# Cross-attention's prologue between the steps of the recurrent layer's last tail

### What is the reference?

```python
def _L0_xattn_ref(x, state, ...):            # recurrent layer (RWKV)
    xn = _ln(x, ln1_w, ln1_b); sx = _token_shift(xn, state[:, 1])
    ...                                      # r, k, v, w, g from five mixes of xn and sx
    _, outs = jax.lax.scan(step, s0, xs)     # s = k v^T + w s, over the 256 tokens
    att = ...                                # group norm of outs per head
    x = x + att * g @ Wo.T
    xn2 = _ln(x, ln2_w, ln2_b); sx2 = _token_shift(xn2, state[:, 0])
    xk = xn2 + sx2 * ffn_maa_k; xr = xn2 + sx2 * ffn_maa_r
    rr = jax.nn.sigmoid(xr @ ffn_Wr.T); kk = jnp.square(jax.nn.relu(xk @ ffn_Wk.T))
    return x + rr * (kk @ ffn_Wv.T)

def _L1_xattn_ref(hidden_states, encoder_hidden_states, mask, ...):
    x = layer_norm(hidden_states, ln1_w, ln1_b)
    q = x @ q_w + q_b; k = enc @ k_w + k_b; v = enc @ v_w + v_b     # 16 heads of 32
    attn = jax.nn.softmax(where(mask, q k^T * scale, min))
    hidden = (attn v) @ cproj_w + cproj_b + hidden_states
    y = jax.nn.gelu(layer_norm(hidden, ln2_w, ln2_b) @ fc_w + fc_b, approximate=True)
    return hidden + y @ proj_w + proj_b
```

### What was edited?

B's prologue is split into steps, and these are put between the steps of the last element's tail. The full barrier `end_a` stays ahead of B's rounds; ahead of B's first steps there is now a smaller one, `end_s`, which waits for all of A but the tail (`N_*` and `K_*`). For this the tensors that the tail uses have moved to the front of A's SBUF, and those of B's prologue to the back of B's, with a filler between. The q, k, v and output weights are loaded at slot 12 of the last round of A, where they were loaded after it. Elements 0 and 1 are both loaded ahead of the MLP weights. The steps are the functions of before.

```diff
@@ phase A's tensors: the tail's are now ahead of those of the recurrence
+        same, g2, att, sq, x1, stat2, mv2, pr2, xl, xn2, xk, xr = ...
         m1 = sb(ca, "m1", [128, EC, NG * MAA])
...
@@ round_a
                 for name, ahead, *more in SLOTS.get(slot - lag, ()):
                     do(name, ahead, *more)
+                if slot == 12 and isinstance(i, int) and i == B - 1:
+                    do("first_b", 0)
@@ phase_a
             do("x1", B - 1)
-            do("first_b", B - 1)
             do("S_end", B - 1)
             do("N", B - 1)
+            first("end_s")
             do("N_out", B - 1)
+            first("b_stat", 0)
             do("N_affine", B - 1)
             do("N_gate", B - 1)
+            first("b_norm", 0)
+            first("b_split", 0)
+            both("wo", 0)
+            first("b_turn", 0, 0)
+            first("b_turn", 0, 1)
+            first("b_cx", 0)
+            first("b_hn", 0)
+            both("wo", 1)
+            do("k_stat", B - 1)
+            first("b_need", 0)
+            first("b_k", 0, 1, 0)
+            first("b_k", 0, 1, 1)
+            do("k_norm", B - 1)
+            do("k_turn", B - 1, 0)
+            do("k_turn", B - 1, 1)
+            first("b_qk", 0, 1, 0)
+            do("k_shift", B - 1)
+            first("b_k", 0, 0, 0)
+            first("b_k", 0, 0, 1)
+            do("k_xk", B - 1)
+            do("k_xr", B - 1)
+            first("b_qk", 0, 0, 0)
+            first("b_split", 1)
+            both("fk", 0)
+            first("b_k", 0, 1, 2)
+            first("b_k", 0, 1, 3)
+            both("fk", 1)
+            first("b_stat", 1)
+            both("fr", 0)
+            first("b_norm", 1)
+            both("fr", 1)
+            both("fv", 0)
+            both("fv", 1)
+            first("b_need", 1)
+            do("save", B - 1)
...
+        s_done = [n for n in a_done if n not in (N_PE, N_ACT, N_DVE, K_PE, K_ACT, K_DVE, K_POOL)]
+
+        def end_s(eng):
+            for s in s_done:
+                eng.wait_ge(s.sem, B * s.per)
@@ phase B's tensors: those of the prologue are now behind the others and a filler
         hb = sb(cb, "hb", [128, TJ, E])
+        sb(cb, "apart", [128, 2304])
+        WQH, WQL, rows, mhalf_b, h_in, cx, cxh, cxl, mk8, bstat, bmv, bve, brstd, hn, hnl, hnh, qk = ...
@@ the first steps of the sync engine, ACT and POOL
+        def pool_first(pool):
+            end_s(pool)
+            pool.memset(mhalf_b[:, :], -0.5).then_inc(b_const, 1)
+            pool.wait_ge(b_const, 2)
+
+        def sp_first(sp):
+            end_s(sp)
+            sp.wait_ge(saved, 16 * (B - 1))
+            sp_h(sp, 0)
+            sp_cx(sp, 0)
+            sp_mk(sp, 0)
+            for dst, src in loads_b:
+                sp.dma_start(dst, src).then_inc(b_in1, 16)
+            sp_h(sp, 1)
+            sp_cx(sp, 1)
+
+        def act_first(act):
+            end_s(act)
+            act.wait_ge(q_in, 16 * len(loads_q))
@@ block.sync
             end_a(sp)
-            sp_h(sp, 0)
-            sp_cx(sp, 0)
-            sp_mk(sp, 0)
-            for dst, src in loads_b:
-                sp.dma_start(dst, src).then_inc(b_in1, 16)
             for n, (dst, src) in enumerate(loads_m[:6]):
                 if n == 2:
                     sp.wait_ge(split_lo, len(QKVO))
                 sp.dma_start(dst, src).then_inc(m_in, 16)
-            sp_b(sp)
+            rounds_b(sp, sp_round)
```

More of the change, by code:

```diff
@@ L92, in build @@
         half_gn = sb(ca, "half_gn", [128, 2, EC])
+        same = sb(ca, "same", [128, 128])
+        g2 = sb(ca, "g2", [128, EC, T])
+        att = sb(ca, "att", [128, EC, T])
+        sq = sb(ca, "sq", [128, EC, T])
+        x1 = sb(ca, "x1", [128, TJ, E])
+        stat2 = sb(ca, "stat2", [128, TJ, 6])
+        mv2 = sb(ca, "mv2", [128, TJ, 2])
+        pr2 = sb(ca, "pr2", [128, EC])
+        xl = sb(ca, "xl", [128, TJ, E])
+        xn2 = sb(ca, "xn2", [128, EC, T + 1])
+        xk = sb(ca, "xk", [128, EC, T])
+        xr = sb(ca, "xr", [128, EC, T])
         m1 = sb(ca, "m1", [128, EC, NG * MAA])
@@ L97, in build @@
         d1 = sb(ca, "d1", [128, EC, DEC])
-        same = sb(ca, "same", [128, 128])
         toall = sb(ca, "toall", [128, EC, 128], F32R)
@@ L122, in build @@
         vhl = sb(ca, "vhl", [128, 2, EC, T], F32R)
-        g2 = sb(ca, "g2", [128, EC, T])
         s0t = sb(ca, "s0t", [128, 2, EC, S])
@@ L129, in build @@
         st = sb(ca, "st", [128, NRING, 2, T])
-        att = sb(ca, "att", [128, EC, T])
-        sq = sb(ca, "sq", [128, EC, T])
         th = sq[:, 0:2, :]
@@ L134, in build @@
         vmean = zv[:, 0, 0:128].rearrange("p (c h) -> p c h", c=EC)
-        x1 = sb(ca, "x1", [128, TJ, E])
-        stat2 = sb(ca, "stat2", [128, TJ, 6])
-        mv2 = sb(ca, "mv2", [128, TJ, 2])
         ve2 = small[:, 8:10]
@@ L140, in build @@
         nmr, nmr2 = small[:, 12:14], small[:, 14:16]
-        pr2 = sb(ca, "pr2", [128, EC])
-        xl = sb(ca, "xl", [128, TJ, E])
-        xn2 = sb(ca, "xn2", [128, EC, T + 1])
         sx2 = xl[:, :, :].rearrange("p j (a t) -> p (j a) t", a=2)
-        xk = sb(ca, "xk", [128, EC, T])
-        xr = sb(ca, "xr", [128, EC, T])
         kk = sx2
@@ L952, in phase_a, with first, both @@
             do("x1", B - 1)
-            do("first_b", B - 1)
+            def first(name, *more):
+                if name in p:
+                    p[name](eng, *more)
+            def both(name, j):
+                do(name, B - 1, j, 0)
+                do(name, B - 1, j, 1)
             do("S_end", B - 1)
             do("N", B - 1)
+            first("end_s")
             do("N_out", B - 1)
+            first("b_stat", 0)
             do("N_affine", B - 1)
             do("N_gate", B - 1)
[L959 to L965, removed]
+            first("b_norm", 0)
@@ L978, in build @@
         cb = ctx.enter_context(ExitStack())
[L979 to L987, removed]
-        mneg = sb(cb, "mneg", [128, T])
[L989 to L996, removed]
+        mneg = sb(cb, "mneg", [128, T])
         vt = sb(cb, "vt", [128, TJ, E])
@@ L1007, in build @@
         hb = sb(cb, "hb", [128, TJ, E])
+        sb(cb, "apart", [128, 2304])
+        WQH = sb(cb, "WQH", [128, 4, EC, E], F32R)
+        WQL = sb(cb, "WQL", [128, 4, EC, E], F32R)
+        rows = sb(cb, "rows", [128, 2, E])
+        mhalf_b = sb(cb, "mhalf_b", [128, TJ])
+        h_in = sb(cb, "h_in", [128, TJ, E])
+        cx = sb(cb, "cx", [128, EC, T])
+        cxh = sb(cb, "cxh", [128, EC, T], F32R)
+        cxl = sb(cb, "cxl", [128, EC, T], F32R)
+        mk8 = sb(cb, "mk8", [128, T], U8)
+        bstat = sb(cb, "bstat", [128, TJ, 6])
+        bmv = sb(cb, "bmv", [128, TJ, 2])
+        bve = sb(cb, "bve", [128, TJ])
+        brstd = sb(cb, "brstd", [128, TJ])
+        hn = sb(cb, "hn", [128, EC, T])
+        hnl = sb(cb, "hnl", [128, EC, T], F32R)
+        hnh = sb(cb, "hnh", [128, EC, T], F32R)
+        qk = sb(cb, "qk", [128, 2, EC, T])
         b_in1 = sem("b_in1")
@@ L1468, in rounds_b @@
             round_of(eng, B)
-        def sp_b(sp):
+        def pool_first(pool):
[10 more added lines that the diff above has]
+                sp.dma_start(dst, src).then_inc(b_in1, 16)
             sp_h(sp, 1)
             sp_cx(sp, 1)
[L1473 to L1508, removed]
+        def act_first(act):
+            end_s(act)
+            act.wait_ge(q_in, 16 * len(loads_q))
         b_done = [L_PE, KQ_PE, V_PE, C_PE, SC_PE, T_PE, PV_PE, HN_ACT, CX_ACT, KQ_ACT, P_OUT, E_ACT, AO_ACT, L_DVE, MASK_DVE,
@@ L1833, in _ @@
                 sp.dma_start(dst, src).then_inc(mix_in, 16)
-            phase_a(sp, {"x": sp_x, "loads": sp_loads, "s0": sp_s0, "P_shift": sp_shift, "x1": sp_x1, "save": sp_save, "first_b": sp_first_b})
+            phase_a(sp, {"x": sp_x, "loads": sp_loads, "s0": sp_s0, "P_shift": sp_shift, "x1": sp_x1, "save": sp_save, "first_b": sp_first_b, "end_s": sp_first})
             end_a(sp)
-            sp_h(sp, 0)
-            sp_cx(sp, 0)
-            sp_mk(sp, 0)
-            for dst, src in loads_b:
-                sp.dma_start(dst, src).then_inc(b_in1, 16)
             for n, (dst, src) in enumerate(loads_m[:6]):
@@ L1856, in _ @@
             phase_a(act, {"weights_in": wait_weights, "X_norm": x_act_norm, "k_norm": k_act_norm, "X_turn": x_act1, "X_hid": x_act_hid, "P_zk": p_act, "P_vr": p_act_vr, "G": g_act,
-                          "S": s_act, "S_begin": s_act_begin, "S_end": s_act_end, "N": n_act, "N_affine": n_act_affine, "k_turn": k_act1, "fk": k_act_fk, "fr": k_act_fr})
+                          "S": s_act, "S_begin": s_act_begin, "S_end": s_act_end, "N": n_act, "N_affine": n_act_affine, "k_turn": k_act1, "fk": k_act_fk, "fr": k_act_fr,
+                          "end_s": act_first, "b_split": act_split, "b_turn": l_act_turn, "b_cx": l_act, "b_qk": l_act_kq})
             end_a(act)
-            act.wait_ge(q_in, 16 * len(loads_q))
-            act_b(act)
+            rounds_b(act, act_round)
             end_b(act)
@@ L1880, in _ @@
```

(15 more changed lines are left out.)

### Where does the old version spend its time?

How to read it: one execution, slowest core, us unless ns; L and a number is a source line. 1 busy time by engine, 2 the same in 40 slices (tenths; PEclk the granted TensorE clock), 3 DMA queues, 4 the chain that set the end, 5 groups by cost and what they waited for, 6 DMA issues and landing times. The chain is left out here.

```text
span 3556.9 us, 59841 instructions
## 1 busy us (share of the span) xinstructions
PE 3185.4 (90%) x18432; PEld 2273.4 (64%) x18432; DVE 2339.9 (66%) x4518; ACT 1236.0 (35%) x3438; POOL 1433.8 (40%) x1447
## 2 busy tenths in 40 slices
PE   6899999999999999999985688888888699999999
PEld 4565555555565555555542566666666499999998
DVE  4988989888888888898882455555555443333333
ACT  2232232223223232223222466666666422222221
POOL 2655556554556456555550344444444100000000
PEclk9899999999999999999987899999999799999999
DMA  4000110101000100100002211111110110000000
GB/s 143 11 22 25 31 31 8 31 26 31 15 24 25 32 28 10 29 28 25 16 9 107 84 43 48 36 42 42 48 36 25 63 36 35 35 35 35 35 26 28
DMA packets 95086, 127.73 MB, mean 36 GB/s; under 512 B 21568, under 2 KB 46912, under 8 KB 94880
## 3 DMA queue, kind: packets, MB, share of 16 engines
q1 hardware_dynamic: 94880, 125.21, 11.0%
HBM read 83.22 MB, written 25.17 MB: 30 GB/s over the span
## 5 line engine op out<-in xcount | busy, mean ns | idle before, releaser
L626 POOL TENSOR_TENSOR st<-st,r_ 128x512 f32<-128x512 f32 x512 | 694.6, 1363 | 797.1 <-DVE st L612 797.1
L612 DVE TENSOR_TENSOR_SCAN st<-w_,kv 128x512 f32<-128x512 f32 x512 | 764.3, 1495 | 0.0
L414 PE MATMUL bank<-x,W 128*128 128x256 f32 x2048 | 544.9, 412 | 0.0
L414 PEld LDWEIGHTS bank<-x,W 128*128 128x128 f32 x2048 | 395.5, 203 | 109.7 <-issue 37.1
L1328 POOL TENSOR_SCALAR sc<-sc,rden 128x256 f32<-128x256 f32 x512 | 254.2, 510 | 442.9 <-DVE rden L1301 442.8
L596 DVE TENSOR_TENSOR kv<-bank,k_ 128x510 f32<-128x510 f32 x512 | 343.7, 674 | 108.2 <-PE bank L538 95.1
L1668 DVE CAST glh<-gl 128x256 fp32r<-128x256 f32 x256 | 76.9, 300 | 414.8 <-ACT gl L1658 414.8
L538 PEld LDWEIGHTS bank<-vhl,toall 64*128 64x128 f32 x1024 | 150.6, 191 | 310.5 <-issue 149.0
L1282 DVE CUSTOM_DVE_ANT_0 sc<-bank,mneg 128x256 f32<-128x256 f32 x512 | 195.3, 418 | 203.3 <-PE bank L1239 188.9
L538 PE MATMUL bank<-vhl,toall 64*128 64x256 f32 x1024 | 255.0, 339 | 80.4 <-DVE kv L596 79.9
L1658 ACT ACTIVATE gl<-bank,fcb 128x256 f32<-128x256 f32 x256 | 121.6, 475 | 534.2 <-PE bank L1062 521.2
(11 more groups left out here) (178 smaller groups left out, 6347.9 us busy)
## 6 DMA issues: line engine op xcount, KB each, us to landing
W<-in_w_b SPq DMA_DIRECT2D x12, 1024.0 KB, 9.1
x_t<-in_x SPq DMA_DIRECT2D x16, 512.0 KB, 3.7
vhl<-vhi SPq DMA_DIRECT2D x256, 32.0 KB, 1.8
vhl<-vlo SPq DMA_DIRECT2D x256, 32.0 KB, 1.8
x<-in_x SPq DMA_DIRECT2D x16, 512.0 KB, 3.9
scratch<-xk SPq DMA_DIRECT2D x16, 512.0 KB, 2.9
h_in<-scratch SPq DMA_DIRECT2D x16, 512.0 KB, 3.6
cx<-in_ctxt SPq DMA_DIRECT2D x16, 512.0 KB, 3.8
```

The lines of the kernel that those rows point to most:

```text
L414: last = pe.matmul(bank[:, half * T:(half + 1) * T], W[:, wt, i, c * 128:(c + 1) * 128], x5[:, g, i, :], start=(i == 0), stop=(i == EC - 1))
L612: dve.tensor_tensor_scan(st[:, n % NRING].rearrange("p c t -> p (c t)"), w_[:, par, two, :].rearrange("p c t -> p (c t)"), kv[:, n % NKV]. ...
L626: pool.tensor_tensor(st[:, n % NRING], st[:, n % NRING], r_[:, par, 2 * cp:2 * cp + 2, :], ALU.mult).then_inc(S_POOL.sem, 1)
```

### What were the times without the change?

| | |
|---|---|
| time, median of 3 | 3565.33 us (3565.28 to 3574.85) |
| the profiled execution | 3558.65 us, span 3556.9 us |
| PE busy | 3185.4 us (90%) |
| PEld busy | 2273.4 us (64%) |
| DVE busy | 2339.9 us (66%) |
| ACT busy | 1236.0 us (35%) |
| POOL busy | 1433.8 us (40%) |

### What was expected?

The prediction saw no busy engine as the bound, but a chain of hand-overs between two layers. Its terms, 43 - 8 + 2 - 2 = 35 us saved, gave 3530 us, range 3520 to 3543 us.

### Did it help?

New time over old: 0.9878, so faster.

| | before | with the change |
|---|---|---|
| median | 3569.06 us (4 runs, 3565.28 to 3574.85) | 3523.95 us (4 runs, 3522.76 to 3532.69) |
| ratio | | 0.9878, 95% interval 0.9854 to 0.9901 |
| profiled execution, its span | 3558.65 us, 3556.9 us | 3522.76 us, 3521.0 us |

What follows compares the result with a forecast made beforehand.

Steps and rivals of the forecast that it cites:

- 44.7 us less 2 are 43 off the path: Between the tail's last store and the first row maximum: prologue and wait leave the path, about 43 us saved.
- The tail gets longer by 8 us, and the clock gives 2 back: In the last element's tail: added GpSimd and TensorE work costs some 8 us; a fuller TensorE may return 2 us.
- GpSimd's split of the normalized input: On GpSimd, ahead of the tail's own small statistics: pieces of 3.06 and 4.30 us, expected to delay them 4 us.
- 1 us of turns: On TensorE in the tail: turns placed in front of the second output product add 1 us.
- 2.8 us of a k pair: On TensorE in the tail: one pair of k products in front of the second FFN group adds 2.8 us.
- 2 us back from the clock: On TensorE in the tail: fuller work may hold the high clock and give back 2 us.
- 2 us of waiting in round 0: In cross-attention's round 0: element 2's input, now behind six weight loads, was allowed 2 us of waiting.
- The new addresses make the scans dearer by 0.1 us each: In the recurrence: new addresses or ring-buffer alignment cost 512 scans 51 us, ending at 3581 us; chance of slower 0.04.

### Why the direction and the mechanism were right, and the size was too small

**The main cause** is that work which stood between the last element's tail and the first round of cross-attention has left that path. From the issue of the tail's last store to the first row maximum the kernel before took 47.63 us, and the changed one takes 5.33: 42.3 us less. The rest of the hand-over, the tail itself, is 1.8 us shorter in this pair of traces. That makes 44.1 us, against 45 us in the medians (ratio 0.9878, interval 0.9854 to 0.9901). The 1.8 us are within what one code scatters: the unchanged tail took 65.72 us here, and 63.69 and 63.64 us in two other kernels that have it as it was.

**The cause has two parts, and both are shown.** One is a queue: element 1's input was issued behind the MLP weights. With nothing but that order changed in the kernel before, the stretch from the last store to the first maximum fell from 47.63 to 30.50 us, by 17.1. The other is the overlap of the prologue with the tail, which takes the rest, from 30.50 to 5.33 us. The new memory layout and the early load of the weights, which the overlap needs, left the stretch at 47.07 us when they stood alone. The other way round it is the same: with the overlap, but with element 1's input again behind the weights (six of them then, where four stood directly ahead before), the stretch took 28.14 us, 19.5 less than before, and the order brought the other 22.8. The order is worth more there because the queue was longer: VectorE stood for 23.75 us where it had stood for 16.27. Page "DMA: Bandwidth & Descriptors" of the Trainium skill, in the section on queues, rings and completion order, says that on each DMA engine the descriptors of a ring are consumed in order. This case's traces agree: the 16.27 us before vanish when the small load goes first.

**"44.7 us less 2 are 43 off the path": right.** Before, it was 44.7 us from the landing of the tail's last store to the first row maximum. The estimate of what would be left of them was the end of the store and the first scores, 2 us. Measured were 2.4 us, from 1947.9 to 1950.29.

**"The tail gets longer by 8 us, and the clock gives 2 back": this step failed.** A net 6 us of growth was forecast; the tail got 1.8 us shorter, from 65.72 to 63.94 us, and over all six traces tails lie between 63.55 and 64.25 us with parts of the prologue in them and between 63.64 and 65.72 without. These 7.8 us are the greater part of the 9.1 between the 35 us forecast and the 44.1 measured. The terms of the step one by one:

- GpSimd's split of the normalized input, ahead of the tail's own statistics, was put at 4 us of delay. It delayed nothing: it was over at 1905.76 us, as VectorE delivered what those statistics need. They started 24.9 us behind the recurrence's last output product before, and 25.0 with the change. The forecast took the prices of 3.06 and 4.30 us from a place where VectorE was splitting weights with two inputs in SBUF at the same time. In the tail VectorE had nothing to do for most of the cast, and it took 1.04 us; the subtraction took 3.25. Page "SBUF — State Buffer" of the Trainium skill, section "Who interferes with whom", says that a VectorE instruction with two SBUF inputs contends with a GpSimd instruction that reads SBUF. The traces agree: the cast took 3.06, 3.06 and 3.05 us in the three kernels that have it under the weight split, and 1.04 us in the three that have it in the tail.
- The products put into the tail were priced as additions, 1 us of turns and 2.8 us of a k pair, with 2 us back from the clock. The turns cost nothing: the second output product starts 0.85 us behind the end of the first in both kernels, which is TensorE's wait for VectorE. The k pair cost 1.9 us: the second FFN group starts 2.63 us behind the first instead of 0.75. The clock gave 2.9: the q pair filled 4.08 us in which TensorE had stood idle for VectorE, and the first FFN group behind it ran in 3.62 us instead of 6.53, as the granted clock in that part of the tail was 0.93 for 0.70. With the q and second k products taken out of the tail the first group went back to 5.98 us. Page "TensorE: Matmul & The Clock Gate" of the Trainium skill, section "What's actually happening", says that the clock is held low by default and that activity releases it. The traces agree: the group takes 3.62 and 3.63 us with the products in front of it, and 5.84 to 6.53 us behind the idle time.
- But the clock did not make the kernel faster as far as one execution shows. With those products moved behind the tail, tail and hand-over took 63.55 and 68.82 us, as good as 63.94 and 69.27. Inside the tail the time saved in one group and the delay of the next nearly cancel; behind it most of the same products hide under the landing store.

**"2 us of waiting in round 0", for element 2's input: not there.** It stands behind the six weights, but it is wanted 24.4 us after the first maximum (its statistics start at 1974.67 us, with no idle time in front), and in the run that had a 0.5 MB input behind the same six weights all of it was through 21 us after the first issue (1948.1 to 1968.96 us). From the first maximum to the second element's mask it took 37.12 us, and 37.48 before.

**"The new addresses make the scans dearer by 0.1 us each", the rival: not seen.** The 512 scans took 1495 ns on average before and with the change. The recurrence ended 12 us later in the changed kernel's trace than in that of before, and this is not the layout's price as far as the runs can tell: layout and early load alone measured a ratio of 1.0006 (0.9979 to 1.0033), and at the same granted clock its runs took no longer than those of the kernel before (3559.81 and 3561.66 us at 0.951, against 3561.17). Four executions with the new recurrence's code, unchanged among them, ended it between 1881.02 and 1898.11 us. Their mean granted clock until then was 0.94 in the three earlier ones and 0.93 in the latest. A cost of a microsecond or two stays possible.

### What carries over to other kernels?

Before pricing the overlap of a prologue, look at what its waits are: here 17 of 42 us were one small load queued behind large ones that nobody needed yet, to be had by moving two lines. Work that fits into an idle gap of a chain need not cost the chain anything (the turns in 0.85 us, the q pair in 4.08 us), while work outside a gap did (the k pair, 1.9 us); and a price from a crowded place (a GpSimd cast beside a VectorE subtraction) can be three times that in a quiet one. And where one code's executions scatter by more than the question, cut the traces at marks and compare the stretches. The hand-over that the change shortens by 44.1 us read 113.35 and 110.71 us in two traces with its steps unchanged, so it can be read to about 3 us in kernels whose total scatters by 43. Timed runs can be compared at the same granted clock, as long as the change leaves the clock alone.

### What did the runs show of the hardware that was not expected?

- The time of one kernel on one core scatters by 1.2%, in step with the granted clock: 3549.55 us at 0.954 and 3592.69 us at 0.942, on the same chip. Over its 29 runs, those at 0.944 took 3584.51 to 3587.87 us, and those at 0.950 3560.23 to 3565.20 us.
- Behind the same 2.26 us of idle time TensorE ran the same four turns in 0.66 us in one execution and in 1.11 us in another.
- A GpSimd cast of 128x1024 took 1.04 us nearly alone and 3.06 us beside a VectorE subtraction.
